# Four rounds of one graph's multi-head attention turned by TensorE and ScalarE in place of VectorE and DMA

### What does this kernel compute?

```python
x = _layernorm(x + L0(x, adj))       # one head
x = _layernorm(x + L1(x, adj))       # 8 heads, the layer of the change
x = _layernorm(x + L2(x, adj))       # one head
x = _layernorm(x + L3(x, adj))       # 4 heads, an output head, a feed-forward block

# L1, for x of 512 nodes x 256
q, k, v = split_heads(h @ Wq.T + bq), split_heads(h @ Wk.T + bk), split_heads(h @ Wv.T + bv)
scores = jnp.where(mask, -jnp.inf, jnp.einsum('bhqd,bhkd->bhqk', q, k) / np.sqrt(32))
attn = jax.nn.softmax(scores, axis=-1)
out = jnp.einsum('bhqk,bhkd->bhqd', attn, v).transpose(0, 2, 1, 3).reshape(b, n, 256) @ Wo.T + bo
```

### What was edited?

In rounds 1, 3, 5 and 7 of graph 0, TensorE transposes each head's exponentials in four 128x128 tiles into a bank of the two-bank ring `b`, and ScalarE copies the bank into `ptg`. `maximum` writes the tile of such a round in the order of the nodes and not in blocks. A new part `p` holds these steps, so that the engines' lists can place them; the lists are made anew for all engines. All else is as before, and rounds 0, 2, 4 and 6 and the whole of graph 1 keep VectorE's turns and the block moves.

```diff
+          "p": [("turned", q) for q in range(ROUNDS)],
...
+PE_ROUNDS = ((1, 3, 5, 7), ())
+
+
+def turned_by_pe(part, b, h):
+
+    return part in PE_TURNED or (part == "g" and h in PE_ROUNDS[b])
...
     "sp":
-        "17g0 16g1 8b0 8b1 1d0 1e0 1d1 1e1",
+        "9g0 16g1 8b0 8b1 1d0 1e0 1d1 1e1",
     "pe":
...
+        "1a0 1w0 2a0 1a1 1a0 1a1 1a0 2a1 1w0 3a0 1a1 2a0 2a1 1w0 3a1 2g0 1w0 7g0 3w0 2g1 1g0 2w0 1g1 1p0 1w0 1g0 1p0 "
+        "3g1 1p0 1w0 1g0 1p0 1g1 1p0 1g0 1p0 2h0 2p0 1g0 1h0 1p0 1g0 2p0 1g1 1p0 1g0 1h0 2p0 1g1 2p0 2h0 1g1 2h0 1g1 "
...
-    if part in "bw" or (part, b) == ("f", 0):
+    if part in "bwp" or (part, b) == ("f", 0):
         return "b"
...
-                    if stage in ("turn", "round"):
+                    if stage in ("turn", "round") and not turned_by_pe(part, b, h):
...
+            def turn_round(q, b):
+
+                for g in range(HG):
+                    job = jobs["p", b, "ptrans", q, g]
+                    pe.wait_ge(*probs["g"].at(b, HG * q + g + 1))
+                    free(job)
+                    for j in range(T):
+                        last = turn(job, j * P, zbuf("g", b, q)[:, g, j * P:(j + 1) * P])
+                    last.then_inc(job.full, 1)
+                    yield
...
-                last = {pair("g", b, q): q for q in rounds}
+                for q in rounds:
+                    if turned_by_pe("g", b, q):
+                        for g in range(HG):
+                            drained(jobs["p", b, "ptrans", q, g])
+                last = {pair("g", b, q): q for q in rounds if not turned_by_pe("g", b, q)}
...
+            def rows_of_round(q, b):
+
+                for g in range(HG):
+                    if g == 0 and (q >= T or later(b)):
+                        act.wait_ge(*tile_free(b, q))
+                    job = jobs["p", b, "ptrans", q, g]
+                    yield from evacuate(job, ptg[:, q % T, :, g],
+                                        job.bank[:, :].rearrange("p (j a r) -> p a j r", j=T, a=G4))
...
-                dve.tensor_tensor_reduce(by_c(zbuf("g", b, q)[:, g, :]), by_c(job.bank[:, :]), in_order(mask[:, t, :]),
+                z = zbuf("g", b, q)[:, g, :]
+                dve.tensor_tensor_reduce(in_order(z) if turned_by_pe("g", b, q) else by_c(z),
+                                         by_c(job.bank[:, :]), in_order(mask[:, t, :]),
...
-                        for g in range(HG):
+                        for g in range(0 if turned_by_pe(part, b, h) else HG):
                             yield from turn_head(h, g, b)
```

More of the change, by code:

```diff
@@ L115 @@
     "sp":
[1 row of a table removed]
[1 row of a table added]
     "pe":
[4 rows of a table removed]
-    "act":
[4 rows of a table removed]
[5 rows of a table added]
+    "act":
[5 rows of a table added]
     "pool":
-        "1a0 1a1 1g0 1g1 4h0 1h1 1f0 3h1 1f1 2d0 1e0 1b0 1d0 2e0 1b1 1d1 1e1 1d1 1e1 1d1 1e1",
+        "1a0 1g0 1a1 1g1 4h0 1h1 1f0 3h1 1f1 1b0 2d0 1b1 1e0 1d0 2e0 1d1 1e1 2d1 2e1",
     "dve":
[6 rows of a table removed]
[5 rows of a table added]
 }
@@ L190, in fillings @@
             yield [("scores", h, g) for g in range(HG)]
+        elif stage == "turned":
+            for g in range(HG if turned_by_pe("g", b, h) else 0):
+                yield [("ptrans", h, g)]
         elif stage == "hattn_rest":
@@ L393, in graph_layers @@
         number_in_s = {key: n for keys in users.values()
-                       for n, key in enumerate(key for key in keys if key[0] not in PE_TURNED)}
+                       for n, key in enumerate(key for key in keys if not turned_by_pe(*key))}
         def zbuf(part, b, h):
@@ L442, in before_in_z @@
                 return {"t": attended(B - 1), "b": (s_mask, 1)}.get(pair(part, b, h))
-            if last[0] in PE_TURNED:
+            if turned_by_pe(*last):
+                if last[0] == "g":
+                    last = ("p",) + last[1:]
                 job = jobs[last[:2] + ("ptrans", last[2], t)]
@@ L479, in attended, with tile_free @@
             return job.full, job.count
+        def tile_free(b, h):
+            m, t = divmod(h, T)
+            if t < HALF:
+                return half_attended.at(b, m)
+            outputs = jobs["h", b, "hattn", m - 1, 0] if m else jobs["h", b - 1, "hattn", K - 1, 0]
+            return outputs.full, outputs.count
         block = ctx.enter_context(nc.Block())
@@ L527, in steps @@
                         else:
[L529 to L533, removed]
+                            if h >= T or later(b):
+                                sp.wait_ge(*tile_free(b, h))
                             dst = ptg[:, h % T]
@@ L870, in steps @@
                         yield from hattn(h, int(stage == "hattn_rest"), b)
+                    elif stage == "turned" and turned_by_pe("g", b, h):
+                        yield from turn_round(h, b)
                     elif stage == "first":
@@ L1051, in steps @@
                             yield from turned_rows(part, h, b, t)
+                    elif stage == "turned" and turned_by_pe("g", b, h):
+                        yield from rows_of_round(h, b)
                     elif stage == "first":
```

### What does the profiler show before the change?

How to read it: one execution, slowest core, us unless ns; L and a number is a source line. 1 busy time by engine, 2 the same in 40 slices (tenths; PEclk the granted TensorE clock), 3 DMA queues, 4 the chain that set the end, 5 groups by cost and what they waited for, 6 DMA issues and landing times. The chain is left out here.

```text
span 361.7 us, 4802 instructions; the slowest of 8 cores (354.2 to 361.7 us)
## 1 busy us (share of the span) xinstructions
PE 303.6 (84%) x1546; PEld 209.7 (58%) x1546; DVE 222.9 (62%) x571; ACT 195.8 (54%) x445; POOL 34.3 (9%) x35
## 2 busy tenths in 40 slices
PE   2789997896765869788799999999799999997870
PEld 2779665343333547356465657588365856785650
DVE  0315579969969996977945655523737364408356
ACT  2567125555452588386437793345987863237520
POOL 0110010000120100104100000200000011302222
PEclk9958998599689888999899999999999999999895
DMA  7996006866885464565440522002242213000001
GB/s 199 311 319 203 3 1 143 199 142 148 197 188 123 110 150 108 127 137 130 96 103 2 117 58 58 2 0 61 64 110 52 67 35 81 2 29 0 29 0 59
DMA packets 34328, 35.85 MB, mean 99 GB/s; under 512 B 4352, under 2 KB 32256, under 8 KB 33920
## 3 DMA queue, kind: packets, MB, share of 16 engines
q1 hardware_dynamic: 34304, 35.55, 39.7%
HBM read 9.32 MB, written 1.05 MB: 29 GB/s over the span
## 5 line engine op out<-in xcount | busy, mean ns | idle before, releaser
L766 PE MATMUL b_ring<-ptb,whb 128*128 128x512 f32 x128 | 58.4, 609 | 4.6 <-DMA ptb<-Sb 2.6
L970 ACT ACTIVATE Zg<-Zg,GQ 128x512 f32<-128x512 f32 x48 | 34.3, 716 | 26.7 <-DVE GQ L1202 26.7
L766 PEld LDWEIGHTS b_ring<-ptb,whb 128*128 128x128 f32 x128 | 24.3, 194 | 33.2 <-issue 31.9
L1214 DVE STREAM_TRANSPOSE Sg<-Zg 128x512 f32<-128x512 f32 x56 | 36.1, 686 | 6.4 <-ACT Zg L970 3.5
L697 PE MATMUL b_ring<-W,xtb 128*128 128x258 f32 x128 | 30.9, 385 | 2.0 <-ACT whb L924 1.1
L1214 DVE STREAM_TRANSPOSE Sb<-Zb 128x512 f32<-128x512 f32 x40 | 26.1, 695 | 10.2 <-ACT Zb L948 9.9
L1202 DVE CUSTOM_DVE_ANT_1 Zg<-s_ring,mask 128x512 f32<-128x512 f32 x48 | 30.6, 680 | 1.1 <-PE s_ring L782 1.1
L707 PE MATMUL s_ring<-W,ht 128*128 128x258 f32 x128 | 28.7, 380 | 0.0
L697 PEld LDWEIGHTS b_ring<-W,xtb 128*128 128x128 f32 x128 | 23.5, 190 | 7.5 <-ACT whb L924 2.2
L707 PEld LDWEIGHTS s_ring<-W,ht 128*128 128x128 f32 x128 | 24.1, 190 | 4.0 <-issue 0.5
L1192 DVE CUSTOM_DVE_ANT_1 Zb<-Zb,mask 128x512 f32<-128x512 f32 x24 | 15.8, 702 | 16.0 <-ACT Zb L939 16.0
(11 more groups left out here) (194 smaller groups left out, 570.3 us busy)
## 6 DMA issues: line engine op xcount, KB each, us to landing
ptg<-Sg SPq DMA_DIRECT2D x96, 128.0 KB, 2.7
ptb<-Sb SPq DMA_DIRECT2D x48, 128.0 KB, 2.6
ptg<-Sb SPq DMA_DIRECT2D x32, 128.0 KB, 2.7
W<-w_dram SPq DMA_DIRECT2D x2, 1024.0 KB, 13.0
ptb<-Sg SPq DMA_DIRECT2D x16, 128.0 KB, 2.6
xb<-x_dram SPq DMA_DIRECT2D x2, 512.0 KB, 6.1
Zb<-adj_dram SPq DMA_DIRECT2D x1, 1024.0 KB, 7.8
ht<-w3t_dram SPq DMA_DIRECT2D x1, 1024.0 KB, 9.4
```

Of the source, the lines that this page charges most:

```text
L766: last = pe.matmul(job.bank[:, :], whb[:, h % 2, j, k * P:(k + 1) * P], back_pt("b", b, h)[:, :, :, j, :].rearrange("p a t r -> p t a r"), ...
L970: act.activation(z, z, ACT.Exp, bias=GQ[:, q % 2, g:g + 1], scale=-1.0, accum_out=zs1[:, t, HG * m + g:HG * m + g + 1]).then_inc(probs["g" ...
L1214: dve.transpose(S[p][:, half, :, tile].rearrange("p c j r -> p c (j r)"), by_c(Z[p][:, t])).then_inc(turned(p, n, t)[0], 1)
```

### What were the times without the change?

| | before |
|---|---|
| time, median of 2 runs | 366.36 us (365.33 to 367.38) |
| the profiled execution: its own time | 363.84 us |
| the profiled execution: span of the slowest core | 361.7 us (cores 354.2 to 361.7) |
| busy PE / DVE / ACT / POOL | 303.6 / 222.9 / 195.8 / 34.3 us |
| share of the span | 84% / 62% / 54% / 9% |

### What happened to the run time?

The kernel now needs 1.1% less time.

| | before | after |
|---|---|---|
| time, median | 366.22 us (13 runs) | 362.43 us (14 runs) |
| ratio, with 95% interval | | 0.989 (0.986 to 0.9919) |
| the profiled execution: its own time | 363.84 us | 362.1 us |
| span of the slowest core in it | 361.7 us | 359.9 us |
| median span of the 8 cores in it | 360.9 us | 354.3 us |

A forecast was written before the change was run, and what follows sets the result against it. The prediction took VectorE to bound the stretch from 60 to 120 us: 9.9 us of turns saved less 4 us charged for TensorE's queue is about 6 us, so 366.4 less 6 gives 360.4 us, range 355 to 367 us.

The forecast's parts named there:

- VectorE sets the pace of graph 0's rounds: From 60 to 120 us, VectorE limits: busy 52.6 of 60 us, against TensorE 44.4 and ScalarE 30.1 us.
- Sixteen turns of 0.62 us go, 9.9 us: Where VectorE limits, the change removes sixteen turns from it, 0.62 us each, 9.9 us in all.
- I expect its new write order to cost nothing: The masking on VectorE keeps its count, and writing its tile in a new order was put at no cost.
- 64 transposes of 0.24 us, 15.6 us: Transposes added to TensorE take 15.6 us, just the time it is idle from 60 to 120 us.
- 4 us charged for TensorE's fuller queue: TensorE, nearly full and in order, waits for exponentials and two banks before the next scores: 4 us off the gain.
- Half of graph 0's block moves, which no engine on that path waits for much: In graph 0 half of the block moves go; engines there hardly waited for them, so no gain was counted.
- The strongest way to the other side, TensorE's added 15.6 us outweighing the 9.9: TensorE becomes the rounds' limit at clock 0.74, VectorE waits for scores: 5.7 us slower, 372 us; no separate chance given.

### Why the prediction came out as it did

**VectorE sets the pace of graph 0's rounds: held.** The masking with a strided write, put into the kernel before and nothing else changed, made it 3.7 us slower. With 36 of the 64 new transposes left out of the changed kernel its time did not move (ratio 0.988 against 0.989). With the masking's write made contiguous again, graph 0's rounds took 3.5 to 3.9 us less at like clock.

**Sixteen turns of 0.62 us go, 9.9 us: held.** VectorE has 555 instructions after and 571 before.

**"I expect its new write order to cost nothing": this step failed.** Each of the sixteen maskings whose tile is written with a step of four words takes 1.10 us instead of 0.68, and they start 0.94 us apart where contiguous ones start 0.61 apart: 16 x 0.33 = 5.3 us, more than half of the 9.9. So VectorE's busy time is 223.5 us, no less than the 222.9 before, and 218.0 us once the write is contiguous. Of the 5.3 us the whole kernel shows 3.7 when they are added to the kernel before and about 1.9 when they are taken from the changed one, the latter with intervals that overlap. The diff had the strided pattern in it, and the rows had nothing of that form: the masking before read its mask with the same step and showed no loss, from which nothing follows for writes.

The Trainium skill says in "Vector Engine (DVE) Microarchitecture Reference", section 5.2, that a stream keeps its full rate only while it comes in runs of at least two adjacent words. For another operation it gives 1.71 ns per column where the destination hops 4 KiB on every element, 2.50 where it steps 24 words, and 1.054 where all is contiguous. By these, as estimates, 512 columns would take 0.34 or 0.74 us more; the step of four words here took 0.33 us more, at the price of the long hop. In "SBUF — State Buffer", section "Door 1: The DMA port swizzle", it says that each access that crosses to a new line of 16 bytes pays, with which the run agrees, and also that 4 fp32 can be strided over for free; here the step of 4 fp32 was not free, and the measurement decides.

**64 transposes of 0.24 us, 15.6 us: mis-sized.** The row it came from was of a stretch at a mixed clock. In the changed kernel four take 0.63 us at full clock, 10.1 us in all, and 1.06 us at half.

**4 us charged for TensorE's fuller queue: near in size only on cores at half clock, and the cause another.** VectorE's waits in graph 0's rounds were 7.2 us in the median before. They are 5.9 us on the four cores that kept the full clock and 10.1 to 11.6 us on the three where it fell. The 36 transposes left out changed no more than 1 us of it; the two banks were not tested by themselves. The new order puts graph 1's first query projection, weight products and round 1's transposes between the scores of rounds 1 and 2 of graph 0. At full clock (2.4 GHz) that is 6.2 us from scores to scores, and VectorE waits 1.5 us. On cores where the granted clock is 0.50 (1.2 GHz) there it is 10.4 us, and VectorE waits 5.7 us. Ahead of the fall, at 54.6 to 55.7 us, TensorE had run 128x2 products, on one core also a few transposes, and on the cores that kept the full clock it ran the same ones. In the kernel before the clock fell there on all eight cores, to 0.52 to 0.69 from 55 to 70 us, but VectorE was then busy for 14.5 to 15.0 of the 15 us: its own work hid it. The VectorE time that the change took away was also what hid TensorE's slow stretch.

**"Half of graph 0's block moves, which no engine on that path waits for much": this failed too, in the kernel's favour.** In the kernel before the last product of graph 0's attention waited 0.2 to 3.1 us for moved blocks and then took 1.9 us, or 3.3 to 3.6 us on the five cores whose clock had fallen, and VectorE waited for it 3.1 us in the median of the cores. After, the product reads ScalarE's copies of round 7, takes 1.9 us, and VectorE waits 0.3 us for it. A wait of some 3 us went that had been put at nothing. Which part of it is due to the moves and which to the new order was not tested.

**The opening, not in the forecast.** The first masking of graph 0 starts at 52.2 us of the span in the median of the seven traces with the new lists and at 51.0 us in the two with the old ones: about 1 us lost before the rounds begin.

**So the main cause of the measured 3.8 us:** 9.9 us of turns came off the engine that limits and 5.3 us of strided writes came onto it, and VectorE's busy time in graph 0's rounds fell by 5 us, from 53 to 48, on every core. Its waits decide the rest: they fell by about 1 us where TensorE kept its full clock and grew by 3 to 4 us where it was at half, with one wait of up to 6 us for scores. In the two traces a core's time from the first masking to the first output add fell from a median of 60.5 to 54.5 us, but only to 59.7 us on the slowest core, and the slowest core is the metric. With half of the last layer's weight products and half of one query projection left out, that stretch took 55.8 us or less on all eight cores; the kernel's ratio was 0.985, its interval overlapping the 0.989 of the change, and the half-clock time was shorter too, so how much the clock alone costs the kernel stays open. Moving the scores forward instead only moved the wait, to 7.8 us for the next projection. The stages behind pass on what the rounds gain: from before to after the first output adds of the eight cores moved by +1.0, +1.2, -6.4, +1.4, -5.1, -2.7, -9.1 and -6.8 us, and the core ends by +0.8, +1.0, -6.8, -1.0, -7.7, -2.7, -9.3 and -10.0 us.

**The new order by itself is not the gain.** With the new lists but VectorE's turns the kernel took 375.67 us, 3% more than before; part of that comes from where the turns were put back, as one wait of 4.8 us stands before such a turn.

**The strongest way to the other side, TensorE's added 15.6 us outweighing the 9.9: did not come.** With 36 of the 64 transposes left out, the rounds were no more than about 1 us shorter at like clock.

The forecast of 6 us less, within 355 to 367 us, had its direction from the right engine. That its size was near 3.8 is luck: a charge made for the wrong reason stood where two costs it had not seen, a strided write and a half-clock backlog, belonged, and a wait for block moves that it had put at nothing paid part of them back.

### What carries over to other kernels?

When a change turns a layout by another engine, look at the access pattern of the step that feeds it, writes above all; price it from a row of that very pattern, or count it as unknown. When the limiting engine gets lighter, list what its work was hiding, stretch by stage and core by core: with a metric of the slowest core, a gain of the typical core counts only if the least lucky one has it too. And do not judge typical and slowest core from one execution of each kernel: here that gave 6.6 against 1.8 us, and all executions together about 3 against 2.5.

### What did the runs show of the hardware?

- A VectorE masking of 128x512 fp32 that writes with a step of four words takes 1.10 us in the mean (1.04 to 1.17) against 0.68 us for a contiguous write; reading a bf16 mask with a step of four costs nothing that shows (0.69 us with it in part `g`, 0.69 us without it in part `f`).
- The same program at the same place ran at granted clock 1.00 on some cores of one execution and at 0.50 on others (55 to 70 us: 1.00 on core 7, 0.54 on core 3), and at half clock the scores of four heads take 2.09 us instead of 1.14. The Trainium skill says in "TensorE: Matmul & The Clock Gate", Part 1, that the clock passes all or half of its pulses by how busy the array was of late. The trace agrees on the two levels; it does not show what set them, as TensorE was busy for all of the microseconds ahead of the fall on core 3, and core 7 ran the same instructions at full clock.
